# A graph layer on one core: TensorE's signals by drains, wider signal groups, and last stages with fewer steps

## The edit

TensorE's semaphores in the sort and in passes 1 to 3 are raised by a drain behind the matmuls, no longer by the last matmul; pass 0 keeps the matmul, and groups of four. The histogram signals every second block; three signals of the normalization loop become one. Passes 2 and 3 hold eight sums of 256 columns in PSUM (four of 257 before) and signal each fourth; pass 1 keeps four and two. The pass-0 sort columns come after each group of four products, with a ring of 16. The leaky step is ReLU(a) - slope * ReLU(-a). In the stage after pass 3 the mean's scale is applied after the second weight matrix, one normalization does for two, gamma is folded into the experts' and the router's weights and beta into their biases (in turns 16 to 23 of pass 3), and ScalarE applies the normalization.

```diff
+    def width(p):    return FC if p < 2 else F
+    def banked(p):   return 4 if p < 2 else 8
+    def group(p):    return 2 if p == 1 else 4
-    AB = 4
-    GP = 2
-    RING = 8
+    RING = (8, 16)
-    LEAD = 6
+    LEAD = 8
...
+        def chunk_sum(p, k):
+            j = k % banked(p)
+            return PS[:, 4 + j, 0:FC] if p < 2 else PS[:, 4 + j // 2, (j % 2) * F:(j % 2 + 1) * F]
...  (VectorE, add_chunk)
-                if k % GP == 0:
-                    dve.wait_ge(s_mm[p], i * (U // GP) + (k // GP + 1))
+                if k % group(p) == 0:
+                    dve.wait_ge(s_mm[p], i * (U // group(p)) + (k // group(p) + 1))
...
-                TT(a, a, PS[:, 4 + k % AB, 0:FC], ALU.add).then_inc(s_acc[p], 1)
+                TT(a, a, chunk_sum(p, k), ALU.add).then_inc(s_acc[p], 1)
...  (TensorE, product_pass)
-                        if k % GP == 0:
-                            pe.wait_ge(s_acc[p], i * U + (U + k + GP - AB))
-                        m = MM(PS[:, 4 + k % AB, 0:FC], ohg[:, k, :], gbuf[:, k, :], start=True, stop=True)
-                        if k % GP == GP - 1:
-                            m.then_inc(s_mm[p], 1)
+                        if k % group(p) == 0:
+                            pe.wait_ge(s_acc[p], i * U + (U + k + group(p) - banked(p)))
+                        m = MM(chunk_sum(p, k), ohg[:, k, :], gbuf[:, k, 0:width(p)], start=True, stop=True)
                         if body is not None:
                             body(i, k)
+                        if k % group(p) == group(p) - 1:
+                            if p:
+                                signal(s_mm[p])          # pe.drain().then_inc(...)
+                            else:
+                                m.then_inc(s_mm[p], 1)
+                            if columns:
+                                for c in range(k + 1 - group(p), k + 1):
+                                    sort_column(1, i, c)
...  (leaky step between passes 1 and 2, VectorE; ScalarE makes both ReLUs)
-                a, v = scaled(1, n)
-                link(TT(a, a, v, ALU.mult))
-                TT(a, a, vecs[:, 0, :].unsqueeze(1).broadcast_to([P, R7, F]), ALU.add).then_inc(s_hz, 1)
-                dve.wait_ge(s_hr, n + 1)
-                link(TS(a, a, 0.0, a_col[:, 0:1], ALU.min, ALU.mult))
-                TT(a, a, positive[n % 2], ALU.add).then_inc(s_fin, 1)
+                for b in range(n * R7, (n + 1) * R7):
+                    m = STT(out=accs[1][:, b, 0:F], in0=accs[1][:, b, 0:F], scalar=inv[:, 1, b:b + 1], in1=vecs[:, 0, :],
+                            op0=ALU.mult, op1=ALU.add)
+                m.then_inc(s_hz, 1)
+                if n:
+                    leaky(n - 1)                         # one STT
...  (stage after pass 3)
-                norm(..., s_v1, s_d1, q, n)
-                norm(..., s_v2, s_d2, q, n).then_inc(s_xh, 1)
+                TS(rstd[:, 0, 0:n], mv[:, 0:n, 1], 1.0 + EPS, EPS * EPS, ALU.mult, ALU.add).then_inc(s_v1, 1)
...  (GpSimd: removed)
-                link(gp.tensor_tensor(v, v, fr["gb"][:, 0, :].unsqueeze(1).broadcast_to([P, n, F]), ALU.mult))
-                gp.tensor_tensor(v, v, fr["gb"][:, 1, :].unsqueeze(1).broadcast_to([P, n, F]), ALU.add).then_inc(s_xf, 1)
...  (TensorE, the sort: histogram, rank)
-                    m.then_inc(s_hist, 1)
+                    if b % 2 or b == NB - 1:
+                        signal(s_hist)
...
-                m.then_inc(s_rank, 1)
...
+                signal(s_rank)
```

More of the change, by code:

```diff
@@ L74, in gps_layer, with width, banked, group @@
     HALF = P // 2
+    NH = (NB + 1) // 2
     IB = 4
     FC = F + 1
-    AB = 4
-    GP = 2
-    RING = 8
+    RING = (8, 16)
+    def width(p):
+        return FC if p < 2 else F
+    def banked(p):
+        return 4 if p < 2 else 8
+    def group(p):
+        return 2 if p == 1 else 4
     SG = 4
-    LEAD = 6
+    LEAD = 8
     OH = 8
@@ L92, in gps_layer @@
     G = 4
+    FOLD = 16
     ER = 4
@@ L182, in gps_layer @@
             "edges": ((2, EC), i32), "key16": ((EC,), f16), "pos": ((EC,), f32), "chunk0": ((EC,), f32),
[L183 to L186, removed]
+            "slot0": ((EC,), f32), "fa0": ((EC,), f32), "fb0": ((EC,), f32)})
+        ring0 = carve(gbuf_flat, {"ohc": ((RING[0], NC), f16), "ohs": ((RING[0], P), f16)})
+        ring1 = carve(region, {"ohc": ((RING[1], NC), f16), "ohs": ((RING[1], P), f16), "ti": ((2, EC), i32),
+                               "ohv": ((2 * RING[1], P), f16), "unp": ((NC,), i32)})
+        at_ohv = RING[1] * (NC + P) // 2 + 2 * EC
+        r["row_of"] = region[:, at_ohv:at_ohv + NB * P // 2].bitcast(f16).rearrange("p (b n) -> p b n", n=P)
+        for name in ("ti", "ohv", "unp"):
+            r[name] = ring1[name]
         ohc, ohs = [ring0["ohc"], ring1["ohc"]], [ring0["ohs"], ring1["ohs"]]
@@ L264, in gps_layer @@
         s_used = sem("s_used")
-        s_stat, s_sd, s_ln, s_xn, s_xt, s_xtc, s_t1, s_t1c, s_lnd, s_lnfree, s_xpad = [
-            sem(n) for n in ("s_stat", "s_sd", "s_ln", "s_xn", "s_xt", "s_xtc", "s_t1", "s_t1c", "s_lnd", "s_lnfree", "s_xpad")]
+        s_stat, s_sd, s_ln, s_xn, s_xtc, s_t1c, s_lnd, s_lnfree, s_xpad = [
+            sem(n) for n in ("s_stat", "s_sd", "s_ln", "s_xn", "s_xtc", "s_t1c", "s_lnd", "s_lnfree", "s_xpad")]
         s_g = [sem(f"s_g{k}") for k in range(U)]
@@ L280, in gps_layer @@
         s_fw = sem("s_fw")
-        (s_fl, s_gr, s_gt, s_gtc, s_u, s_v1, s_d1, s_v2, s_d2, s_xh, s_xf, s_xfd, s_xfree, s_xft, s_xftc, s_lg, s_lgc,
+        (s_gt, s_gtc, s_u, s_z, s_v1, s_d1, s_fold, s_shift, s_xf, s_xfd, s_xfree, s_xft, s_xftc, s_lg, s_lgc,
          s_ei, s_ed, s_ex, s_ecnt, s_etot, s_eoh, s_eohv, s_eused, s_eopen, s_esort, s_iw, s_ready,
          s_it, s_t1e, s_c1, s_up, s_b1, s_ge, s_t2, s_c2, s_dn, s_b2, s_scl, s_yfreed, s_add, s_od) = [sem(n) for n in (
-             "s_fl s_gr s_gt s_gtc s_u s_v1 s_d1 s_v2 s_d2 s_xh s_xf s_xfd s_xfree s_xft s_xftc s_lg s_lgc "
+             "s_gt s_gtc s_u s_z s_v1 s_d1 s_fold s_shift s_xf s_xfd s_xfree s_xft s_xftc s_lg s_lgc "
              "s_ei s_ed s_ex s_ecnt s_etot s_eoh s_eohv s_eused s_eopen s_esort s_iw s_ready "
              "s_it s_t1e s_c1 s_up s_b1 s_ge s_t2 s_c2 s_dn s_b2 s_scl s_yfreed s_add s_od").split()]
+        s_fl = [sem(f"s_fl{n}") for n in range(2)]
         s_ys = [sem(f"s_ys{k}") for k in range(ER)]
@@ L425, in load @@
             def load(q, par, n):
-                if not (isinstance(q, int) and q == 0):
-                    sp.wait_ge(s_v1, q)
+                if not (isinstance(q, int) and q < 2):
+                    sp.wait_ge(s_v1, q * 2 - 3)
                     settle(sp)
-                sp.dma_start(fo["skip"][:, 0:n, :], rows(skip_d, q * G, n)).then_inc(s_fl, 16)
-                sp.dma_start(fo["resid"][:, 0:n, :], rows(resid_d, q * G, n)).then_inc(s_fl, 16)
+                sp.dma_start(skips[par][:, 0:n, :], rows(skip_d, q * G, n)).then_inc(s_fl[par], 16)
+                sp.dma_start(resids[par][:, 0:n, :], rows(resid_d, q * G, n)).then_inc(s_fl[par], 16)
             def store(q, par, n):
@@ L440, in _ @@
             sp.wait_ge(s_fin, 3 * NR7 + 1)
-            load(0, 0, G)
-            by_group(sp, lambda q, par, n: None, lambda q, par, n: None if n < G else load(q + 1, 1 - par, G if (not isinstance(q, int) or q < NG - 1) else 1),
-                     store)
+            by_group(sp, load, lambda q, par, n: None, store)
             sp.sem_inc(s_yfreed, ER)
@@ L688, in _ @@
                 act.wait_ge(s_hz, n + 1)
-                A(positive[n % 2], accs[1][:, n * R7:(n + 1) * R7, 0:F], ACT.Relu).then_inc(s_hr, 1)
+                if n >= 2:
+                    act.wait_ge(s_fin, NR7 + n - 1)
+                a = accs[1][:, n * R7:(n + 1) * R7, 0:F]
+                A(negative[n % 2], a, ACT.Relu, scale=-1.0)
+                A(a, a, ACT.Relu).then_inc(s_hr, 1)
             act.wait_ge(s_dz, 1)
@@ L703, in _, with fold_gamma @@
             idx_pass(2, 0, TURNS)
-            idx_pass(3, 0, TURNS)
+            def fold_gamma(i, k):
+                if k == 12:
+                    act.wait_ge(s_fold, i - FOLD + 2)
+                    settle(act)
+                    for kt in range(KT):
+                        w = fr["w1"][:, ds(i - FOLD, 1), kt, :].rearrange("p a h -> p (a h)")
+                        A(w, w, ACT.Copy, scale=fr["gb"][:, 0, kt:kt + 1])
+            idx_pass(3, 0, FOLD)
+            act.wait_ge(s_fold, 1)
+            for kt in range(KT):
+                A(fr["wr"][:, kt, :], fr["wr"][:, kt, :], ACT.Copy, scale=fr["gb"][:, 0, kt:kt + 1])
+            idx_pass(3, FOLD, FOLD + NE, fold_gamma)
+            idx_pass(3, FOLD + NE, TURNS)
             def act_first(q, par, n):
@@ L711, in act_second @@
             def act_second(q, par, n):
-                for s_v, s_d in ((s_v1, s_d1), (s_v2, s_d2)):
-                    act.wait_ge(s_v, q + 1)
-                    A(sm["rstd"][:, 1, 0:n], sm["rstd"][:, 0, 0:n], ACT.Sqrt).then_inc(s_d, 1)
```

(134 more changed lines are left out.)

68 lines of the change are left out of this document (33 added, 35 removed).

## The program it belongs to

```python
xn = _layernorm(x)
# graph part: two rounds of "mean over edges there, mean over edges back"
h = prelu(hconv(xn, W1, b1), a)            # hconv: xt = x @ W; m = segment_sum(xt[src], dst) / B
h = prelu(hconv(h, W2, b2) + xn, a)        #        out = segment_sum(m[dst], src) / D + b
x = x + h + linear_attention(xn, Wqkv, Wout, bout)
# last part: layer norm, again a norm with gamma and beta, then the two best of 8 experts per row
xf = norm(_layernorm(x)) * gamma + beta
logits = xf @ Wr + br
x = x + sum over top 2 of softmax weight * (gelu(xf @ W1[e] + b1[e]) @ W2[e] + b2[e])
```

## The kernel as it stood

| | |
|---|---|
| median of 3 runs | 8503.78 us (8474.16 to 8515.78) |
| profiled execution, its own time | 8474.16 us |
| its span in the trace | 8472.4 us |
| mean granted TensorE clock | 0.75 |
| busy: PE, weight loads, DVE, ACT, POOL | 55%, 34%, 45%, 16%, 49% |
| first gather of pass 0, last of pass 3 | 1139.6 us, 7488.4 us |

### Its profile

How to read it: one execution, slowest core, us unless ns; L and a number is a source line. 1 busy time by engine, 2 the same in 40 slices (tenths; PEclk the granted TensorE clock), 3 DMA queues, 4 the chain that set the end, 5 groups by cost and what they waited for, 6 DMA issues and landing times. The chain is left out here.

```text
span 8472.4 us, 93336 instructions
## 1 busy us (share of the span) xinstructions
PE 4660.7 (55%) x16858; PEld 2896.0 (34%) x16859; DVE 3781.5 (45%) x11251; ACT 1384.7 (16%) x4213; POOL 4111.4 (49%) x4256
## 2 busy tenths in 40 slices
PE   3126976666666656555554455455444444454796
PEld 1014533333333333333332233333222323334564
DVE  5105754444444444444445444444433334467323
ACT  0004843333333310000000000000000000000242
POOL 3661034444444455555554556666566656632342
PEclk7557988888778868777786677777666666666898
DMA  2002012212222242222223333333532222231114
GB/s 86 0 20 73 0 40 59 58 56 60 58 58 59 59 103 87 79 82 80 80 84 74 104 108 111 108 111 108 136 107 83 85 83 83 84 76 46 34 62 131
DMA packets 330997, 639.22 MB, mean 75 GB/s; under 512 B 81808, under 2 KB 201444, under 8 KB 330448
## 3 DMA queue, kind: packets, MB, share of 16 engines
q0 software_dynamic: 191808, 490.67, 21.4%
q1 hardware_dynamic: 131396, 140.16, 5.1%
q10 hardware_dynamic: 7756, 7.97, 0.3%
HBM read 551.49 MB, written 87.01 MB: 75 GB/s over the span
## 5 line engine op out<-in xcount | busy, mean ns | idle before, releaser
L525 POOL DMA_INDIRECT gbuf<-table,idxb x3520 | 3360.2, 955 | 2957.4 <-ACT idxb L650 1182.6
L1342 PE MATMUL PS<-gbuf,ohg 128*128 128x257 f32 x7040 | 2512.7, 488 | 2860.6 <-DVE acc L940 1530.4
L1342 PEld LDWEIGHTS PS<-gbuf,ohg 128*128 128x128 f32 x7040 | 1552.4, 239 | 3744.7 <-DVE acc L940 1947.3
L940 DVE TENSOR_TENSOR acc<-acc,PS 128x257 f32 x3520 | 1495.7, 425 | 2871.4 <-remote 1116.7
L949 DVE TENSOR_SCALAR ohg<-iota,dl 128x128 f32<-128x128 f16 x2664 | 796.4, 306 | 557.7 <-issue 535.6
L1311 PE MATMUL PS<-region 128*128 128x440 f16 x3328 | 844.0, 381 | 0.0
L650 ACT COPY idxb<-idx 128x4 int32 (+1 forms) x884 | 168.0, 190 | 3684.5 <-DVE acc L940 2899.3
L640 ACT ACTIVATE region<-region,acc 128x128 f16<-128x128 f16 x838 | 336.4, 401 | 1287.7 <-DVE region L891 1102.4
L1311 PEld LDWEIGHTS PS<-region 128*128 128x128 f16 x3328 | 352.9, 106 | 331.5 <-issue 91.2
L534 POOL DMA_INDIRECT scattered_d<-acc x384 | 370.2, 964 | 140.5 <-issue 123.3
L890 DVE TENSOR_SCALAR region<-iota_c,acc 128x880 f16<-128x880 f16 x838 | 392.0, 468 | 53.1 <-issue 53.1
(11 more groups left out here) (282 smaller groups left out, 3805.4 us busy)
## 6 DMA issues: line engine op xcount, KB each, us to landing
gbuf<-table,idxb POOLq DMA_INDIRECT x3520
table<-acc SPq DMA_DIRECT2D x21, 896.0 KB, 6.7
region<-xt_d SPq DMA_DIRECT2D x98, 128.0 KB
gbuf<-ye_d SPq DMA_DIRECT2D x12, 1024.0 KB, 7.9
xpad_d<-acc SPq DMA_DIRECT2D x1, 6272.0 KB, 21.8
xn_d<-acc SPq DMA_DIRECT2D x49, 128.0 KB
xt_d<-acc SPq DMA_DIRECT2D x49, 128.0 KB
table<-acc SPq DMA_DIRECT2D x49, 128.0 KB
```

The lines of the kernel that those rows point to most:

```text
L525: gp.indirect_dma_start(gbuf[:, k, 0:F], None, tables[p], bass.IndirectOffsetOnAxis(idxb[:, k:k + 1], 0)).then_inc(s_g[k], 16)
L940: TT(a, a, PS[:, 4 + k % AB, 0:FC], ALU.add).then_inc(s_acc[p], 1)
L1342: m = MM(PS[:, 4 + k % AB, 0:FC], ohg[:, k, :], gbuf[:, k, :], start=True, stop=True)
```

## Expected

It took VectorE's turn, not the gather, to set the pace of the passes. The terms 200 + 90 + 20 + 10 - 10 = 310 us came off 8,503.8, giving 8,190 us, range 8,000 to 8,400.

## On the chip

New time over old: 1.0129, so slower.

The changed kernel takes 8,625.83 us (median of 12 runs, 8,613.49 to 8,648.34), the one before 8,516.14 us in the same comparison (8,470.45 to 8,549.84). The ratio is 1.0129, with a 95% interval of 1.0106 to 1.0152: slower by 1.3%, about 110 us, where 310 us less had been forecast.

What follows compares the result with a forecast made beforehand.

Steps and rivals of the forecast that it cites:

- The drains were put at nothing: Pass 1: swapping the last matmul's signal for a drain was put at about 0; passes 2 and 3 had no drain term.
- the slow part: Start of VectorE's turn in pass 3: adds at 6629.15 and 6633.32 after one at 6621.49, mostly waiting on nothing shown.
- the position stage: Position stage: the change was to gain 10 us there.
- Eight sums in place of four: Passes 2 and 3: TensorE runs ahead, saving 1.8 us of a 25 us turn, 200 us over 110 turns.
- a wait of 1.04 us: Pass 3, VectorE's turn after its slow start: its one real wait for the products, which eight sums were to remove.
- Pass 0 at 0, uncertain by 100: Pass 0: products no longer overlap adds, but the sort columns hide most of that; 0 us, uncertain by 100.
- The stage after pass 3, 90 us less: Stage after pass 3: VectorE's work of about 275 us for 13 groups falls by roughly a third, 90 us.
- The leaky step, 20 us less: Between passes 1 and 2: the changed leaky step gains some 20 us.
- The folding, 10 us more: Folding gamma and beta was to cost 10 us.
- It was to end slower if pass 0 serializes: Pass 0 loses 6 us a turn over 55 turns, drains cancel the buffers' gain: about 8,700 us; slower 0.08.
- VectorE's waits for "issue": Slow start of VectorE's turn in pass 3: waits on nothing shown, guessed as a code fetch or register loads; left unchanged.

## Looking back

### Why the prediction was wrong

The main cause of the slowdown is the drains that raise TensorE's signals. Three pairs of kernels that differ in drains alone, each pair on one chip, show it: 8,629 against 8,398 us where the passes work in groups of two, 8,697 against 8,508 where the kernel before got only the drains of the sort columns and of passes 1 to 3, and, in the change's own groups, 8,587 against 8,490 for the drains of passes 1 to 3, histogram and rank. To the last come 56 us for the sort columns, by the first gather (1,213 and 1,157 us), so some 150 us of the change as it is. The profiles agree where the drains behind the sums are: pass 1 took 1,474 to 1,543 us in six kernels without them and 1,552 to 1,633 in five with them, pass 3 1,353 to 1,380 and 1,380 to 1,417; pass 2 does not tell them apart.

Of the rest, the new groups cost 53 us (8,451 against 8,398 with signals on matmuls), and the last stages, the leaky step and the merged signals give back about as much (8,398 against 8,452 for the kernel before). 150 + 53 - 53 is 150, where the direct comparison found 110. The 150 is added up and not measured, as the changed kernel was not run again beside one without drains. A difference of 40 us is not more than the comparisons allow: the kernel with all signals on matmuls took 8,490 us in one and 8,451 in another, beside a kernel before of 8,450 and 8,452.

Step by step:

- *The drains were put at nothing: in pass 1 "about 0, as the products are not what it waits for in the slow part", in the sum for passes 2 and 3 not at all.* This step failed. It asked only whether VectorE waits for the products, but a drain is a wait of TensorE itself. In one turn of pass 3 of the changed kernel the drains behind chunks 8 to 11 and 12 to 15 lasted 6.17 and 10.98 us, and behind the products of its own group TensorE began nothing until each had ended. What that is worth is the 190 us by which the kernel before grew when it got the drains of the sums and of the sort columns and nothing else (8,697 against 8,508); VectorE's waits for signals ahead of its adds rose there from 1,775 to 2,549 us. A sample could have been had beforehand: the kernel before has 101 drains of its own, and its trace shows how long they last (ns: minimum, median, maximum); 46 of them end more than 5 us after the modelled end of the matmuls ahead of them.

```profile
L1236 PEldq DRAIN  x101: 1273/6520/16342, 1121.6 to 5922.6; - x101
```

- *The forecast forgot what a drain does to the sort ahead of pass 0.* That stretch had no slack: TensorE was 100% busy, 540 matmuls in 100 us. A drain after each four columns stops it about half a microsecond (56 us over 112 drains), and left 464. A gain of 10 us had been forecast for the position stage; up to the first gather 73 us were lost. The busy row of that stretch, read beforehand, says that any pause put into it is paid in full.
- *Eight sums in place of four were to take a wait of 1.04 us and four of eight semaphore waits out of a turn, 200 us over passes 2 and 3.* This failed also where no drain hides it. With signals on matmuls, passes 2 and 3 took 1,367 + 1,362 us with eight sums in groups of four and 1,389 + 1,363 with four in groups of two, 23 us apart, less than a pass varies; another profile of each kernel gave 2,761 and 2,762 us for the two passes. A reason that fits, though no run tests it, stands in the row that was read: the wait of 1.04 us came at 6615.94, after GpSimd had begun its next 16 gathers at 6614.74. They take 20 us, and in that turn time saved under them is not saved. What counts there lies between the last of these gathers and the next start: the late signal, the adds behind it and the row numbers. In the turn of the changed kernel four adds hang on that signal, and GpSimd's stop is 6.44 us in place of 5.33.
- *Pass 0 at 0, uncertain by 100*: right within that, 1,944 against 1,933 us. Over all profiles it cost a little: pass 0 took 1,931 to 1,944 us with groups of four and 1,912 to 1,933 with groups of two, and the gap behind it 52 to 53 against 41 to 42, some 30 us together by the means.
- *The stage after pass 3, 90 us less*: right in kind, too large. From the last gather to the last store it fell from 277 to 238 us, 39. VectorE lost its second normalization, but it then waits 67.7 us for the logits (11.1 us before), and these 68.9 us for ScalarE's copy of the transposed rows ahead of them, a chain that the change did not shorten. The rest of the end did not move (983 to 946 us in all).
- *The leaky step, 20 us less*: right, the gap between passes 1 and 2 fell from 97 to 69 us. *The folding, 10 us more*: it stands inside pass 3 and was not measured apart.
- *It was to end slower if pass 0 serializes and the drains stall TensorE in passes 1 to 3 by as much as the deeper buffers give.* That named half of it: the stall was there, the serialized pass 0 and the gain from the buffers were not.

What stays open: why products end so late. In the changed kernel a drain lasted 11 us behind products whose modelled end lies 3.8 us after their start. It began early, so it was not late in coming; the products' data had been asked for 6 us before they began. But the lateness is not the drain's own, as signals that ride on matmuls come late too. In pass 3 of the kernel before, the second product of a pair, whose matmul carries the signal, ends at 6139.55 by the model, and the add that waits for that signal starts at 6148.62:

```profile
6138.35 1.20 PE L1342 MATMUL PS<-gbuf,ohg 128*128 128x257 f32 x2 [0.75 <-DMA gbuf<-table,idxb]
...
6140.52 2.19 PE L1342 MATMUL PS<-gbuf,ohg 128*128 128x257 f32 x4 [0.97 <-issue]
...
6148.62 0.42 DVE L940 TENSOR_TENSOR acc<-acc,PS 128x257 f32 x1 [6.51 <-remote]
```

Of the signals of pass 3 on record, 29 of 293 came over 5 us after the modelled end of their matmul in the kernel before, 55 of 146 in the changed kernel with signals on matmuls, and 49 of 174 with drains. What the drain adds is seen in the rows above: without it TensorE began the next two products at 6140.52, while that signal was still out, and behind a drain it begins nothing. The Trainium skill says, in "Perfetto Trace Analysis", section "Tensor Engine Instruction (MATMUL, LD_WEIGHTS)", that a matmul's reported end is computed, and that its semaphore goes out only when PSUM has acknowledged the writes; the 8 us between the modelled end and the signal at 6410 are within what that allows, and don't prove it. Open too is what ends VectorE's waits for "issue", which the forecast guessed at, and where the rest of the groups' 53 us lies beyond the 30 in pass 0 and the gap behind it.

On the signals that were replaced: the Trainium skill, "TensorE: Matmul & The Clock Gate", section "The cost: per-tile semaphore tail", says of small matmuls packed side by side into the array that one increment on the last of them is sound, and puts an increment at about 26 ns. No trace here isolates that figure; what the runs show is that giving up the increment for a drain cost 190 us where nothing else was changed.

### What to carry to other kernels

A drain was no cheaper way to signal here: it keeps TensorE from running ahead, so leave the increment on the last matmul unless the drain is needed, and put no drain into a stretch where TensorE is 100% busy. In a loop that a producer paces, ask before counting on a wait whether it lies between the end of the producer's burst and its next start; the sums that were to take out one under the burst gave nothing here. And where the reference itself wanders by 0.8% between comparisons, change one thing at a time beside its partner on one chip, and run the changed kernel itself beside them.

### What was not expected of the hardware

A drain on TensorE, among 1,259 in a run, took from 13 ns to 27.7 us. Most ended with the matmuls ahead of them, 897 within 0.1 us of the modelled end, but 175 outlasted it by more than 5 us. Signals on matmuls came as late (up to 13.2 us after the modelled end in pass 3 of the kernel before), only TensorE went on meanwhile. With drains the order of the work around them mattered more than without: the key and value products ahead of a signal instead of behind it were worth 68 us in pass 1 (1,564 against 1,632), and with signals on matmuls 3 us (1,505 against 1,508).
